# Two token batches instead of three in the expert layer of a two-layer decoder (158 slot tiles instead of 189)

## The chip, the cores and the metric

The kernel runs on one core of a Trainium2 chip. The metric is device time in microseconds (us) of one execution; lower is better. Engines: PE is TensorE (matmuls), PEld its weight load, DVE is VectorE, ACT is ScalarE, POOL is GpSimd, SP is SyncE, which here only issues DMAs.

## The reference

The model is a decoder of two layers on x of 2 x 1024 tokens x 256 values: a Hyena convolution, a cross attention and a slot mixer, then an attention across the two sequences, a second cross attention, and a mixture of experts. After each part stands a layer norm. The change touches the last part alone, which in the reference is:

```python
logits = xf @ gate_weight.T                       # xf: 2048 tokens x 256; 32 experts
scores = sigmoid(logits)
sfc = scores + e_score_correction_bias
group_scores = sfc.reshape(T, 8, 4).max(-1)       # the best 4 of 8 groups stay
masked = where(mask of those groups, sfc, 0)
_, topk_idx = top_k(masked, 6)                    # 6 experts of a token
tw = scores[topk_idx]; tw = tw / tw.sum() * 2.5
for each expert e:                                # I = 128
    g = xf @ gu[e][:I].T;  u = xf @ gu[e][I:].T
    routed += combine[:, e] * ((silu(g) * u) @ dn[e].T)
shared_out = (silu(xf @ shared_gate.T) * (xf @ shared_up.T)) @ shared_down.T
x = layernorm(x + routed + shared_out)
```

## The kernel before

A tile is 128 rows (tokens) of 256 values in float32; the 2048 tokens are 16 token tiles, held in SBUF as `m.X`. The function `experts` (from L1900 on) does the last part. It sorts (token, expert) pairs by expert, so that each **slot tile** of 128 rows belongs to one expert. How many rows an expert gets is known only on the chip, while the program is fixed. So each batch of token tiles gets as many slot tiles as could ever be needed, each expert's last tile being part full: `SLOT_TILES` (L44) is (128 * 6 * n + 32 * 127) // 128 for n token tiles. `BATCHES` (L43) splits the 16 token tiles into 4, 8 and 4, which gives 55 + 79 + 55 = 189 slot tiles. `FIRST` holds where each batch's slot tiles begin (0, 55, 134), `LAST` is the number of the last batch (2), and `pairs` lists (batch, token tile, choice k), by batch, then k, then token tile: 24, 48 and 24 of them.

**Buffers in HBM.** `sorted_rows` (L1844) makes one array `sorted` and one array `outputs` for each batch. `clear_rows` (L1852) fills each `sorted` with zeros, at about 507 to 541 us, during an earlier part of the model.

**Routing.** DVE finds the experts of token tiles 0 to 3 (`route(*BATCHES[0])`), and then those of tiles 4 to 15 in one call (`route(BATCHES[1][0], TILES)`). From the masks, `positions` (L2054) on TensorE counts rows per expert, DVE turns the counts into whole tiles (`count_tiles`, L2248 to 2254), and TensorE adds up the positions of all rows (L2068 a start for each batch, L2071 one matmul for each token tile but the last, over 32 columns for each later token tile of its batch, L2072). `places` (L2256) makes row numbers of them. `owners_of` (L2079) and `own_offsets` (L2274 to 2278) find the expert of each slot tile. `positions` and `owners_of` are called once for batch 0 and once for all later batches together, but `count_tiles`, `places`, `own_tiles` and `own_offsets` once for each batch. Afterwards DVE works out the weights (`weigh`, `share_out`) and begins the loop.

**Scatter.** POOL issues `spread_out` (L1996), one indirect DMA for each pair, 96 in all: it writes the 128 rows of a token tile to their places in `sorted`. In between it multiplies for the shared experts (L1992). Batch 0 is scattered first, then the others.

**The tile loop.** For each slot tile j: SP loads it (`fetch`, L1959 to 1966) into a ring of 6 buffers; TensorE transposes it (`turn_x`, L2115), ACT copies; TensorE multiplies with gate and up weights (L2130); ACT takes silu, DVE multiplies (L2328); TensorE transposes h (L2137), DVE copies it (L2334, `h_copy`); TensorE multiplies with the down weights (L2143); ACT copies the result (L2201) to a ring of 4; SP stores it in `outputs` (`store`, L1968 to 1972). TensorE runs in a software pipeline in which step j transposes tile j + 2 and finishes tile j - 1. SP's order is written out: load j + 6, then store j. The first load of a batch waits until all scatters of this batch have landed:

```python
if j == FIRST[b]:
    sp.wait_ge(spread[b], 16 * TOP_E * (BATCHES[b][1] - BATCHES[b][0]))
if j >= RING:
    sp.wait_ge(x_turned, j - RING + 1)
```

**Gather and sum.** POOL's `bring_back` (L1999 to 2004) issues one indirect DMA for each pair, which fetches its 128 rows from `outputs` into a ring of 8 buffers. Its first gather of a batch waits until every store of that batch has landed. DVE's `take` (L2336 to 2342) adds the rows, times their share, to `m.X`. In the loop DVE makes at most one take for each slot tile, from 12 tiles after the end of a batch on, and only of batches before the last:

```python
if taking < pairs_until(LAST - 1) and j >= FIRST[pairs[taking][0] + 1] + LAG:
    take(taking)
```

After the loop DVE does what is left, in this order; a unit is two token tiles, `units` being their layer norm on DVE and ACT:

```python
for n in range(taking, pairs_until(LAST - 1)):
    take(n)
units(0, BATCHES[LAST][0] // 2)
for n in range(pairs_until(LAST - 1), len(pairs)):
    take(n)
units(BATCHES[LAST][0] // 2, UNITS)
```

SP then writes `out` in four DMAs (L1982), each as soon as its two units are normalised.

Of the kernel before, what the change touches and what calls it, by code (L numbers as in the profile page):

```python
# [39 lines left out]
EXPERTS, GROUPS_E, TOP_GROUPS, TOP_E = 32, 8, 4, 6  # L40
SHARED = 2
ALL_E = EXPERTS + SHARED
BATCHES = ((0, 4), (4, 12), (12, 16))  # L43
SLOT_TILES = tuple((P * TOP_E * (hi - lo) + EXPERTS * (P - 1)) // P for lo, hi in BATCHES)  # L44
RING, STORES, GATHERS, LAG = 6, 4, 8, 12
EMB = 33
# [1805 lines left out]
def clear_rows(sp, m):  # L1852

    sp.wait_ge(m.zeros_set, 1)
    for b in range(len(BATCHES)):
        n = -(-SLOT_TILES[b] // 4)
# [44 lines left out]
def experts(nc, d, m):  # L1901
# [3 lines left out]
    POS, COUNT = 6, 7  # L1905
    LAST = len(BATCHES) - 1
    FIRST = [sum(SLOT_TILES[:b]) for b in range(LAST + 2)]
# [4 lines left out]
    batch_of = lambda j: max(b for b in range(LAST + 1) if FIRST[b] <= j)  # L1912
    pairs = [(b, i, k) for b, (lo, hi) in enumerate(BATCHES) for k in range(TOP_E) for i in range(lo, hi)]
    pairs_until = lambda b: TOP_E * BATCHES[b][1]
    out = d["out"].rearrange("(i p) d -> p i d", p=P)
    with ExitStack() as scope:
# [37 lines left out]
        with nc.Block(no_gpsimd_drain=True) as block:  # L1954
            @block.sync
            def _(sp):
                sp.dma_start(ebias[:, :], rows_of(d["e_bias"])).then_inc(loaded, 16)

                def fetch(j):  # L1959
                    b = batch_of(j)  # L1960
# [3 lines that stand above are left out]
# [524 lines left out]
```

## Time and profile before

| | us |
|---|---|
| median of 3 executions (1065.0 to 1065.87) | 1065.1 |
| the profiled execution, its own time | 1067.48 |
| its span, from the first to the last instruction | 1065.7 |
| TensorE busy | 828.8 |
| first store of a slot tile | 711.64 |
| start of the last stretch, after the last store's issue | 1023.76 |

The profile is of one execution. Times in it count from the start of the span. "PE L2115 x2 ... [0.36 <-DMA ex_xg]" means two instructions of line 2115, before which the engine sat idle 0.36 us and that a DMA released. SPq is the queue of SyncE; its times are those of issuing. The chain is followed back from the last instruction, at each step to what released it. In rows of stretches the busy time of an engine is followed by the number of its instructions in brackets.

### The profile page before, as it was taken

Reading aid. Unit: us, or ns where it says so; the run is one execution under the profiler, and the core shown is the slowest. Engines: PE = TensorE matmul, PEld = TensorE weight load, DVE = VectorE, ACT = ScalarE, POOL = GpSimd, SP = SyncE. Lnnn points to the kernel's source line nnn. Section 1 sums busy time; section 2 is a strip of 40 time slices with the busy share of each in tenths; the row PEclk is TensorE's granted clock in tenths of the full one; section 3 lists DMA queues with packets and bytes.
Section 4 is the critical chain, followed back from the end, with each engine's and each line's share of the span. In section 5 each row is a group of like instructions: output and inputs, shape, how many; then the busy total and the mean of one; then the engine's idle time right before and its main releaser. Section 6 shows DMA issues by size and latency. Waiting matters only on the chain. (4 is left out here: it accounts for less than half of the span.)

```text
span 1065.7 us, 13249 instructions
## 1 busy us (share of the span) xinstructions
PE 828.8 (78%) x3501; PEld 560.5 (53%) x3501; DVE 672.4 (63%) x1569; ACT 410.6 (39%) x988; POOL 422.6 (40%) x354
## 2 busy tenths in 40 slices
PE   7796788508772887865967889899999999999940
PEld 2443333203330664633535665578888788888830
DVE  4897688999889755846896674362223532235574
ACT  5463310321131545324013343135555555555540
POOL 0630537564746300200255102777763400035554
PEclk9898989858995998979997988999999999999975
DMA  7000000000020051000994380248876755567753
GB/s 260 1 1 15 1 0 1 1 0 0 1 79 5 26 173 45 1 0 23 397 411 190 146 365 17 84 157 262 266 246 206 221 158 163 158 208 236 235 173 113
DMA packets 88832, 134.38 MB, mean 126 GB/s; under 512 B 14104, under 2 KB 72280, under 8 KB 87482
## 3 DMA queue, kind: packets, MB, share of 16 engines
q1 hardware_dynamic: 79026, 107.92, 29.7%
q0 software_dynamic: 9216, 25.18, 7.5%
q8 instruction: 33, 0.54, 0.2%
q10 hardware_dynamic: 520, 0.43, 0.1%
q14 instruction: 37, 0.30, 0.1%
HBM read 68.87 MB, written 64.62 MB: 125 GB/s over the span
## 5 line engine op out<-in xcount | busy, mean ns | idle before, releaser
L2130 PE MATMUL PS<-EW,ex_xgT 128*128 x756 | 196.1, 382 | 2.3 <-issue 1.8
L2334 DVE COPY IV<-PS 128x128 f32<-128x128 f32 x189 | 55.1, 292 | 195.2 <-PE PS L2137 194.0
L2004 POOL DMA_INDIRECT FW<-outputs,ex_row x96 | 91.6, 954 | 171.0 <-DMA outputs<-zeros 103.1
L2130 PEld LDWEIGHTS PS<-EW,ex_xgT 128*128 128x128 f32 x756 | 128.9, 190 | 14.8 <-issue 4.6
L2143 PE MATMUL PS<-EW,IV 128*128 x378 | 113.0, 381 | 0.0
L1996 POOL DMA_INDIRECT sorted<-X,ex_row x96 | 94.7, 986 | 29.2 <-issue 28.2
L2201 ACT ACTIVATE zeros<-PS 128x256 f32<-128x256 f32 x189 | 72.6, 384 | 50.5 <-PE PS L2143 50.0
L2195 ACT ACTIVATE IV<-PS 128x128 f32<-128x128 f32 x189 | 52.5, 278 | 86.7 <-PE PS L2130 86.7
L2115 PE MATMUL PS<-ident,ex_xg 128*128 128x128 f32 x378 | 72.7, 274 | 2.0 <-DMA ex_xg<-sorted 1.2
L2189 ACT ACTIVATE ex_xgT<-PS 128x256 f32<-128x256 f32 x189 | 71.4, 378 | 2.7 <-PE PS L2115 2.7
L2143 PEld LDWEIGHTS PS<-EW,IV 128*128 128x128 f32 x378 | 57.1, 191 | 14.3 <-issue 0.3
L2115 PEld LDWEIGHTS PS<-ident,ex_xg 128*128 128x128 f32 x378 | 52.1, 141 | 23.7 <-DMA ex_xg<-sorted 5.2
L249 PE MATMUL PS<-FW,ident 128*128 128x512 f32 x12 | 11.0, 1075 | 61.6 <-DVE cv_sums L452 34.5
L827 ACT ACTIVATE cv_z<-PS 128x512 f32<-128x512 f32 x32 | 16.9, 598 | 106.3 <-PE PS L777 67.4
L2328 DVE TENSOR_TENSOR IV<-IV,PS 128x128 f32<-128x128 f32 x189 | 52.9, 280 | 0.0
L2137 PE MATMUL PS<-ident,IV 128*128 128x128 f32 x189 | 51.6, 273 | 0.5 <-DVE IV L2328 0.3
L868 POOL TENSOR_TENSOR cv_t<-cv_t 128x512 f32<-128x512 f32 x16 | 23.6, 1476 | 67.3 <-DVE cv_t L921 67.3
L331 PE MATMUL PS<-ident,X 128*128 128x128 f32 x160 | 26.3, 299 | 27.8 <-DVE X L309 17.4
L567 PE MATMUL PS<-XT,pj_w 128*128 128x512 f32 x96 | 46.5, 641 | 0.0
L2342 DVE SCALAR_TENSOR_TENSOR X<-FW,ex_share,X 128x256 f32<-128x256 f32 x80 | 37.8, 479 | 12.8 <-DMA FW<-outputs,ex_row 12.8
L667 DVE SCALAR_TENSOR_TENSOR pj_taps<-pj_padded,cols,pj_taps 128x2048 f32<-128x2048 f32 x12 | 40.4, 3370 | 6.7 <-ACT pj_taps L647 6.5
L921 DVE TENSOR_TENSOR cv_t<-PS,cv_hs 128x512 f32<-128x512 f32 x64 | 39.3, 679 | 8.1 <-PE PS L777 8.1
(394 smaller groups left out, 1743.4 us busy)
## 6 DMA issues: line engine op xcount, KB each, us to landing
ex_xg<-sorted SPq DMA_DIRECT2D x189, 128.0 KB, 2.8
outputs<-zeros SPq DMA_DIRECT2D x189, 128.0 KB
sorted<-zeros SPq DMA_DIRECT2D x2, 7168.0 KB, 40.1
EW<-in_experts SPq DMA_DIRECT2D x8, 1536.0 KB, 19.7
sorted<-zeros SPq DMA_DIRECT2D x1, 10240.0 KB, 45.8
XT<-in_xT SPq DMA_DIRECT2D x4, 512.0 KB, 8.6
X<-in_x SPq DMA_DIRECT2D x4, 512.0 KB, 5.3
out<-X SPq DMA_DIRECT2D x4, 512.0 KB, 3.1
```

Of the source, the lines that this page charges most:

```text
L567: ins = t.matmul(m.PS[:, n % 4, :], W[:, k, c * P:(c + 1) * P], m.XT[:, k, g * BANK:(g + 1) * BANK], start=k == 0, stop=k == KD - 1)
L1996: pool.indirect_dma_start(m.sorted[b][:, :], bass.IndirectOffsetOnAxis(ap=row[:, i, k:k + 1], axis=0), m.X[:, i, :], None).then_inc(spread ...
L2004: pool.indirect_dma_start(YG[:, n % GATHERS, :], None, m.outputs[b][:, :], bass.IndirectOffsetOnAxis(ap=row[:, i, k:k + 1], axis=0)).then_ ...
L2115: ins = t.transpose(m.PS[:, XB + j % 2, k * P:(k + 1) * P], XG[:, j % RING, k * P:(k + 1) * P], m.ident[:, :])
L2130: ins = t.matmul(m.PS[:, GB + j % 2, 0:D], XGT[:, j % 2, k, :], weights_of(j, k * D), start=k == 0, stop=k == KD - 1)
L2137: t.transpose(m.PS[:, TB + j % 2, 0:P], HG[:, j % 2, :], m.ident[:, :]).then_inc(h_turned, 1)
L2143: t.matmul(m.PS[:, DB + j % 2, 0:D], HGT[:, j % 2, :], weights_of(j, 2 * D), start=True, stop=True).then_inc(downed, 1)
L2189: a.activation(XGT[:, j % 2, :, :], m.PS[:, j % 2, 0:KD * P].rearrange("p (k t) -> p k t", k=KD), ACT.Copy).then_inc(x_ready, 1)
L2195: a.activation(SG[:, j % 2, :], m.PS[:, 2 + j % 2, 0:P], ACT.Silu).then_inc(silued, 1)
L2201: a.activation(Y[:, j % STORES, :], m.PS[:, 6 + j % 2, 0:D], ACT.Copy).then_inc(y_ready, 1)
L2328: v.tensor_tensor(HG[:, j % 2, :], SG[:, j % 2, :], m.PS[:, 2 + j % 2, P:2 * P], ALU.mult).then_inc(h_ready, 1)
L2334: v.tensor_copy(HGT[:, j % 2, :], m.PS[:, 4 + j % 2, 0:P]).then_inc(hT_ready, 1)
```

## The change

The middle and the last batch become one batch of 12 token tiles. The slot tiles are 55 + 103 = 158, `LAST` is 1, `FIRST` is (0, 55, 158), and there are 24 and 72 pairs. Every other line is as it was; what is made from these constants follows (buffers, waits, loops).

```diff
-BATCHES = ((0, 4), (4, 12), (12, 16))
+BATCHES = ((0, 4), (4, 16))
 SLOT_TILES = tuple((P * TOP_E * (hi - lo) + EXPERTS * (P - 1)) // P for lo, hi in BATCHES)
```

## Rows read from the trace of the kernel before

**Rows 1.** The page: busy us of TensorE (share of the span) and the other engines.

```profile
PE 828.8 (78%) x3501; PEld 560.5 (53%) x3501; DVE 672.4 (63%) x1569; ACT 410.6 (39%) x988; POOL 422.6 (40%) x354
```

**Rows 2.** Stretches, end of the loop and after it: busy us by engine, clock, DMA share, GB/s.

```profile
935.00:1024.00 89.00, 87.83 (x471) 71.51 (x469) 43.85 (x153) 50.21 (x159) 45.40 (x48) 1.00 0.73 223
1024.00:1066.00 42.00, 0.00 (x0) 0.00 (x0) 24.25 (x83) 7.98 (x18) 23.42 (x24) 0.51 0.43 131
```

**Rows 3.** Chain that ended last, around the end of the tile loop.

```profile
1023.76 1.74 DMA outputs<-zeros
1025.93 0.94 POOL FW L2004
```

**Rows 4.** Copies of h (L2334, one per tile), counted in one stretch.

```profile
709.50:972.80 263.30, 46.10 (x158) 1.00 0.68 211
```

**Rows 5.** Timeline of SP: loads (L1966) and stores (L1972) of tiles.

```profile
791.60 0.35 SPq L1966 DMA_DIRECT2D ex_xg<-sorted  x1
...
935.39 0.32 SPq L1972 DMA_DIRECT2D outputs<-zeros  x1
...
972.05 0.32 SPq L1972 DMA_DIRECT2D outputs<-zeros  x1
...
973.68 0.32 SPq L1972 DMA_DIRECT2D outputs<-zeros  x1
...
1015.69 8.38 SPq L1972 DMA_DIRECT2D outputs<-zeros  x7
```

**Rows 6.** Timeline: routing tables on DVE, POOL and TensorE, 684 to 688 us.

```profile
684.37 0.21 DVE L2254 TENSOR_SCALAR ex_tiles<-ex_tiles 32x128 bf16<-32x128 f32 x1
...
684.86 1.77 DVE L2254 TENSOR_SCALAR ex_tiles<-ex_tiles 32x128 bf16<-32x128 f32 x1
685.26 1.27 POOL L1992 TENSOR_TENSOR FW<-FW,IV 128x512 f32<-128x512 f32 x1
...
686.68 0.28 PE L2068 MATMUL PS<-ex_below,ex_tiles 32*128 32x256 bf16 x1 [2.71 <-DVE ex_tiles L2254]
...
686.89 0.58 PE L2071 MATMUL PS<-ex_mask,ones 128*128 128x224 bf16 x7
```

**Rows 7.** Timeline of DVE: owners of the tiles, and the first product of the loop.

```profile
693.39 0.35 DVE L2278 TENSOR_SCALAR ex_owner<-PS 1x79 int32<-1x79 f32 x2 [2.38 <-PE PS L2083]
...
708.85 0.29 DVE L2328 TENSOR_TENSOR IV<-IV,PS 128x128 f32<-128x128 f32 x1
```

**Rows 8.** Timeline of POOL: the last scatter of rows to sorted.

```profile
792.77 0.96 POOL L1996 DMA_INDIRECT sorted<-X,ex_row  x1 [0.30 <-issue]
```

**Rows 9.** Scatters (L1996) and loads (ex_xg): us from issue to landing, least, median, most.

```profile
DMA to landing us min/median/max: 2.4/2.4/3.4
...
DMA to landing us min/median/max: 2.0/2.8/4.2
```

**Rows 10.** Timeline of TensorE: the transposition of tile 55.

```profile
795.43 0.38 PE L2115 MATMUL PS<-ident,ex_xg 128*128 128x128 f32 x2
```

**Rows 11.** Timeline after the loop: POOL gathers (L2004), DVE sums (L2342) and norms (L288, L309).

```profile
1024.88 0.75 DVE L288 BATCH_NORM_STATS2 ln_st<-X 128x6 f32<-128x256 f32 x2
...
1034.37 0.41 DVE L309 TENSOR_SCALAR X<-X,ln_rstd,ln_shift 128x256 f32<-128x256 f32 x1
...
1039.14 0.95 POOL L2004 DMA_INDIRECT FW<-outputs,ex_row  x1 [0.30 <-issue]
...
1055.40 0.95 POOL L2004 DMA_INDIRECT FW<-outputs,ex_row  x1 [0.30 <-issue]
...
1058.14 0.48 DVE L2342 SCALAR_TENSOR_TENSOR X<-FW,ex_share,X 128x256 f32<-128x256 f32 x1 [0.78 <-DMA FW<-outputs,ex_row]
1058.66 0.75 DVE L288 BATCH_NORM_STATS2 ln_st<-X 128x6 f32<-128x256 f32 x2
...
1061.61 0.41 DVE L309 TENSOR_SCALAR X<-X,ln_rstd,ln_shift 128x256 f32<-128x256 f32 x1
```

**Rows 12.** Gathers of the last 42 us: xcount, busy us, mean ns, idle before them.

```profile
L2004 POOL DMA_INDIRECT FW<-outputs,ex_row x24 | 23.4, 976 | 12.6 <-issue 6.4 <-DMA outputs<-zeros 5.6 <-DVE X L2342 0.6
```

## The prediction

> **What bounds the kernel now.** I began with the page: TensorE is busy for 828.8 of 1065.7 us [rows 1], so the first question is where work for it disappears and what runs when it doesn't. The stretches answer that [rows 2]. From 935 to 1024 us, inside the tile loop, it is busy for 87.83 of 89 us at a granted clock of 1.00 (2.4 GHz): the loop is TensorE's. From 1024 to 1066 us it does nothing, and POOL issues 24 gathers. The chain of waits shows the hand-over [rows 3]: the last store of a slot tile is issued at 1023.76, it lands, and POOL's first gather of the last batch starts at 1025.93. From there on POOL is the chain. So the change trades slot tiles (TensorE's price) against gathers that can't start before the loop is over (POOL's price). SP's timeline gives the first price: two neighbouring stores lie 973.68 - 972.05 = 1.63 us apart [rows 5]. The timeline after the loop gives the second: gathers start at 1039.14 and at 1055.40 with 12 between them, so 16.26 / 13 = 1.251 us each [rows 11].
>
> **The loop, less 51.8 us.** DVE copies h once for each slot tile, and up to 972.80 us there are 158 copies [rows 4]; the store that follows the last of them is the one at 973.68 [rows 5]. This is where a loop of 158 tiles would be. Its last seven stores would go faster, as those from 1015.69 on did: 8.38 us from the first issue to the end of the seventh, whose own issue takes 0.32, so 8.06 us for six steps, against 6 x 1.63 = 9.8 [rows 5]. That is 1.7 us off, and the last store comes at 972.0 instead of 1023.8: 51.8 us less for 31 tiles.
>
> **Gathers beside the loop, less 0.4 us.** 48 gathers leave the loop; they used DMA engines beside tiles 134 to 188. From 935.39 to 973.68 lie 38.29 us for 23 tiles [rows 5], 0.8 us more than 23 x 1.63. I take half of it as theirs, with 0 and 0.8 as bounds. POOL and DVE aren't needed there otherwise, so the work that leaves them saves nothing more.
>
> **Routing tables, less 1.5 us.** Today DVE counts tiles for two late batches. The first count's last instruction takes 0.21 us at 684.37, the second's takes 1.77 at 684.86, and TensorE goes on only at 686.68 [rows 6]. With one late batch the wait ends after the first count, at 684.58 plus some 0.05: 2.05 us less. Against it stand more columns in the position matmuls. Within the old batches there were 28 + 6 blocks of 32 columns, now there are 66. Seven matmuls with 28 blocks take 0.58 us [rows 6], so 32 more cost 0.02 each, 0.6 us. Net 1.5 us, bounds 0 and 2.1. It is on the path: TensorE's shared-expert matmuls, the owners at 693.39 and the shares follow each other up to DVE's first product of the loop at 708.85 [rows 7]. One rule speaks against this. The long instruction started 0.40 us before POOL's product (685.26, 1.27 us) and ended 0.10 after it [rows 6]; it looks held by POOL. The Trainium skill, SBUF — State Buffer, section "Who interferes with whom", says of the port pair that DVE and POOL share that whoever issues first gets it for the whole instruction and the other is blocked. By that rule an instruction that began ahead of POOL's product shouldn't be held by it, so the hold would come from POOL's scatter and could catch the remaining count too; the sum would then lose its 1.5 us. The first count ran beside a scatter in 0.21 us, so I keep the gain.
>
> **A new wait in the middle, plus 2.6 us.** The first load of batch 1 (tile 55) used to wait for 48 scatters; now it waits for all 72, whose order and number in front don't change. The last one starts at 792.77 [rows 8] and lands 2.4 us later [rows 9], at 795.2. SP issued this load at 791.60 [rows 5], so it becomes 3.6 us late. A load takes 2.8 us to land [rows 9], and TensorE transposes tile 55 at 795.43 [rows 10], so it had 1.0 us to spare: 2.6 us of stall, once. The scatters move with the routing tables, so both sides shift alike. Behind the waiting load stand the store of tile 49 and the loads of 56 on; that store is 3 us late, and its buffer is asked for again only four tiles (6.5 us) later, so it adds nothing. Bounds: 0 (the scatters finish ahead) and 5.0 (the latest landings, 3.4 and 4.2 us [rows 9], in place of 2.4 and 2.8). The 24 sums of batch 0 stay where they are, from tile 67 on.
>
> **The tail, plus 66.3 us.** 72 gathers in place of 24 run after the loop: 48 x 1.251 = 60.0 us more. DVE is no bound: one sum takes 0.48 us [rows 11]. Today's 23 steps, 1025.93 to 1055.40, take 29.47 us [rows 3, 11], 0.7 more than 23 x 1.251; the extra lies where six units of norm and a rush of sums run beside the gathers. Afterwards two units are normalised there, before the first gather has landed, so I take 0.3 of that off (bounds: 0.7 off, and 1.5 on if the mean pace of 1.281 holds for all 72). At the end six units wait for the last sum instead of two: 1024.88 to 1034.37 is 9.49 us for six, 1058.66 to 1061.61 is 2.95 for two [rows 11], so 6.5 us more. The rest of the end (2.74 us for the last gather, the last `out` DMA) stays.
>
> **The sum.** -51.8 - 0.4 - 1.5 + 2.6 + 60.0 - 0.3 + 6.5 = +15.1 us. The last store comes at 972.0 - 0.4 - 1.5 + 2.6 = 972.7, the last gather starts at about 1064, and the span is 1080.8. The profiled execution's own time was 1067.5, 1.8 above its span and 2.4 above the median; I put the difference on the median, 1065.1 + 15.1 = 1080.2. A difference within 0.2% (2 us) is about what a measurement can't tell from none. Cleared rows (32 tiles of zeros fewer) cost nothing: nothing waits for them in time.
>
> **Rivals.**
> *Cheap gathers (faster).* The tail grows by 71 steps of a price that I read off 24. If a long run of gathers went below 1.251 - 15.1 / 71 = 1.04 us each, the change would win. POOL is busy for only 0.976 of each [rows 12], 0.95 in most, and 0.30 lies between them; if the next instruction overlapped that gap, 71 x 0.30 = 21.3 us would go, giving 1058.9. Against it: the same gap stands before each of the gathers from 1039.14 to 1055.40 [rows 11]. The Trainium skill, DMA: Bandwidth & Descriptors, section "Anatomy of one DMA — SWDGE (gpsimd) path", leans further: one can emit a lot of descriptors before the incremental cost shows. By that rule the DMA engines would set the pace; busy for 0.43 of the last 42 us [rows 2], they spend at most 0.75 us on a gather, which would give 71 x 0.50 = 35.5 us off, 1044.7. The 24 gathers in a row already go at POOL's pace, so I give the rival 3%, whichever price it takes.
> *A heavier middle or tail (slower still).* The wait at tile 55 reaches its upper bound, the table gain vanishes, and the gathers keep 1.281 us: 15.1 + 2.4 + 1.5 + 1.8 = 20.8, giving 1085.9, or more if the longer run slows further. 13%.
> *A hidden middle.* The scatters end before the load is due and the tail keeps its bare pace: 15.1 - 2.6 - 0.4 - 0.6 - 0.4 = 11.1, giving 1076.2. 10%.
> *No net change.* It would need all three of a price of 1.04 us and the rest as forecast, a coincidence: 1%. That the change doesn't do what it says is excluded by the formula for slot tiles.
>
> **How the numbers follow.** My forecast has 73%. The range goes from the hidden middle to the heavier tail, 1076.3 to 1085.5. Slower by over 0.2%: 73 + 13 + 10 = 96%; same 1%; faster 3%.
>
> **What would show it.** Right: 158 copies of h; 72 gathers after the loop at 1.25 us steps, a last store near 973; SP's load of tile 55 released by a scatter and one idle spell of 2 to 3 us on TensorE there; TensorE's positions starting at about 684.6; six units after the last sum. Wrong: gathers of the tail closer than 1.04 us (then it is faster), a step that falls to DVE's sums or waits for landings, or a loop whose step isn't 1.63.

## The result, and the profile after

| | us |
|---|---|
| before, median of 4 (1064.23 to 1065.87) | 1065.05 |
| after, median of 4 (1076.39 to 1079.18) | 1077.63 |
| ratio | 1.012, 95% interval 1.010 to 1.014 |
| profiled execution of after, its own time and span | 1076.39, 1074.6 |

The change makes the kernel 12.6 us slower; 15.1 us were forecast. The first section of the page of after holds the busy row, which answers to [rows 1]:

```profile
PE 771.6 (72%) x3219; PEld 514.9 (48%) x3219; DVE 661.6 (62%) x1500; ACT 380.9 (35%) x895; POOL 421.3 (39%) x354
...
L2004 POOL DMA_INDIRECT FW<-outputs,ex_row x96 | 90.8, 946 | 179.8 <-DMA outputs<-zeros 137.0
L2334 DVE COPY IV<-PS 128x128 f32<-128x128 f32 x158 | 46.1, 292 | 174.2 <-PE PS L2137 174.2
```

TensorE has 57.2 us less work and h is copied 158 times, so the tiles did go. But the 96 gathers (L2004) now stand behind idle spells that sum to 179.8 us, and stores account for 137.0 of them; the page of before has 171.0 and 103.1.

Where the time went is best read in stages. The code ahead of the expert layer is the same, yet that layer begins at 644.27 us before and at 641.43 after (in the ten runs below between 640.7 and 644.2). That spread is none of the change's. So I measure from SP's load of `ex_ebias` (L1957), the first instruction of the layer:

| us | before | after | difference | forecast |
|---|---|---|---|---|
| load of ex_ebias to first store | 67.4 | 64.9 | -2.5 | -1.5 |
| first to last store | 312.1 | 260.3 | -51.8 | -49.6 |
| last store to the end | 41.9 | 107.9 | +66.0 | +66.2 |
| sum | 421.4 | 433.2 | +11.8 | +15.1 |

(Each entry is rounded by itself.)

**The loop and the hand-over.** SP's timeline of after shows two neighbouring stores, and then the last seven:

```profile
955.11 0.32 SPq L1972 DMA_DIRECT2D outputs<-zeros  x1
...
956.74 0.32 SPq L1972 DMA_DIRECT2D outputs<-zeros  x1
...
958.36 8.62 SPq L1972 DMA_DIRECT2D outputs<-zeros  x7
```

The step is 1.63 us as before [rows 5], and the last store is issued at 958.36 + 8.62 - 0.32 = 966.66. The chain of waits goes on from there as it did in [rows 3]:

```profile
966.66 1.68 DMA outputs<-zeros
...
969.07 0.94 POOL FW L2004
```

**The tail.** One row of stretches, from the last store's issue on (columns as in [rows 2]), and the ends of POOL's and DVE's timelines:

```profile
966.98:1074.60 107.62, 0.00 (x0) 0.00 (x0) 46.01 (x122) 7.74 (x18) 68.03 (x72) 0.50 0.36 110
```

```profile
1056.53 0.94 POOL L2004 DMA_INDIRECT FW<-outputs,ex_row  x1 [0.30 <-issue]
1057.78 0.95 POOL L2004 DMA_INDIRECT FW<-outputs,ex_row  x1 [0.31 <-issue]
...
1060.55 0.48 DVE L2342 SCALAR_TENSOR_TENSOR X<-FW,ex_share,X 128x256 f32<-128x256 f32 x1 [0.29 <-DMA FW<-outputs,ex_row]
1061.07 0.75 DVE L288 BATCH_NORM_STATS2 ln_st<-X 128x6 f32<-128x256 f32 x2
...
1070.56 0.41 DVE L309 TENSOR_SCALAR X<-X,ln_rstd,ln_shift 128x256 f32<-128x256 f32 x1
```

TensorE does nothing for 107.62 us. From 969.07 to 1057.78 POOL takes 71 steps of 1.249 us, each with the same 0.30 us gap as in [rows 11]. The sums hide between them, and the norms of six units stand open behind the last sum: 1070.56 - 1061.07 = 9.49 us, where two units took 2.95 [rows 11].

**The middle.** SP's timeline around the load of tile 55 (L1966), and the chain through it:

```profile
786.40 0.32 SPq L1972 DMA_DIRECT2D outputs<-zeros  x1
790.58 0.32 SPq L1966 DMA_DIRECT2D ex_xg<-sorted  x1
790.95 0.42 SPq L1972 DMA_DIRECT2D outputs<-zeros  x1
```

```profile
787.22 3.34 DMA sorted<-X,ex_row
...
790.58 1.91 DMA ex_xg<-sorted
...
792.53 0.44 PE PS L2115 x2
```

The load that followed a store at once in [rows 5] now waits for the last scatter. TensorE stands still for one spell in front of tile 55. In its timeline this is the bracket of 1.70 us:

```profile
792.53 0.44 PE L2115 MATMUL PS<-ident,ex_xg 128*128 128x128 f32 x2 [1.70 <-DMA ex_xg<-sorted]
```

**The routing tables.** The timeline of after, which answers to [rows 6, 7]:

```profile
681.54 0.21 DVE L2254 TENSOR_SCALAR ex_tiles<-ex_tiles 32x128 bf16<-32x128 f32 x1
...
681.81 0.33 PE L2068 MATMUL PS<-ex_below,ex_tiles 32*128 32x384 bf16 x1 [0.67 <-DVE ex_tiles L2254]
...
682.07 1.08 PE L2071 MATMUL PS<-ex_mask,ones 128*128 128x352 bf16 x11
682.43 1.29 POOL L1992 TENSOR_TENSOR FW<-FW,IV 128x512 f32<-128x512 f32 x1
...
683.36 3.70 PE L2038 MATMUL PS<-XT,EW 128*128 128x512 f32 x8
...
688.83 1.42 DVE L2285 TENSOR_SCALAR ex_den<-ex_den 128x16 f32<-128x16 f32 x1
688.94 1.27 POOL L1992 TENSOR_TENSOR FW<-FW,IV 128x512 f32<-128x512 f32 x1
```

and of before, rows that the prediction didn't use, first of TensorE's and DVE's timelines, then of POOL's, then of stretches:

```profile
688.34 4.87 PE L2038 MATMUL PS<-XT,EW 128*128 128x512 f32 x8
...
695.10 0.62 DVE L2285 TENSOR_SCALAR ex_den<-ex_den 128x16 f32<-128x16 f32 x1
```

```profile
694.42 1.26 POOL L1992 TENSOR_TENSOR FW<-FW,IV 128x512 f32<-128x512 f32 x1 [2.91 <-ACT IV L2166]
```

```profile
688.00:690.00 2.00, 2.00 (x8) 1.05 (x7) 1.62 (x11) 0.00 (x0) 1.68 (x2) 0.50 0.37 131
690.00:692.00 2.00, 2.00 (x5) 0.91 (x4) 0.94 (x8) 0.00 (x0) 1.20 (x2) 0.82 0.18 66
```

TensorE's wait for DVE is 0.67 us instead of 2.71 [rows 6]. With it went something that the forecast doesn't have. After the long wait the granted clock of before was 0.50, the 1.2 GHz level, and the eight matmuls that follow took 4.87 us. In after they took 3.70, and the four stretches of 2 us from 681 to 689 all show 1.00. That is 1.2 us more. The other way went L2285. It now runs beside a product of POOL that began 0.11 us later, and takes 1.42 us instead of 0.62. In before it ran beside one too, which had begun 0.68 us earlier. In both it ends 0.04 us after the product.

### The profile page after: what moved, and what is told of

It is laid out like the page before. It is cut to its first block and busy times, and to the rows that moved or that the text cites. A ratio compares the mean times of both kernels' runs of the same rounds, so it can differ in the third digit from the quotient of the medians.

```text
span 1074.6 us, 12077 instructions
## 1 busy us (share of the span) xinstructions
PE 771.6 (72%) x3219; PEld 514.9 (48%) x3219; DVE 661.6 (62%) x1500; ACT 380.9 (35%) x895; POOL 421.3 (39%) x354
## 5 line engine op out<-in xcount | busy, mean ns | idle before, releaser
L2130 PE MATMUL PS<-EW,ex_xgT 128*128 x632 | 163.6, 381 | 2.2 <-ACT ex_xgT L2189 1.3
L2004 POOL DMA_INDIRECT FW<-outputs,ex_row x96 | 90.8, 946 | 179.8 <-DMA outputs<-zeros 137.0
L2334 DVE COPY IV<-PS 128x128 f32<-128x128 f32 x158 | 46.1, 292 | 174.2 <-PE PS L2137 174.2
L2130 PEld LDWEIGHTS PS<-EW,ex_xgT 128*128 128x128 f32 x632 | 107.8, 190 | 12.3 <-issue 4.0
L1996 POOL DMA_INDIRECT sorted<-X,ex_row x96 | 94.8, 988 | 29.1 <-issue 28.2
L2143 PE MATMUL PS<-EW,IV 128*128 x316 | 94.5, 381 | 0.0
L2201 ACT ACTIVATE zeros<-PS 128x256 f32<-128x256 f32 x158 | 60.7, 384 | 42.3 <-PE PS L2143 42.3
L2195 ACT ACTIVATE IV<-PS 128x128 f32<-128x128 f32 x158 | 43.9, 278 | 72.0 <-PE PS L2130 72.0
L2342 DVE SCALAR_TENSOR_TENSOR X<-FW,ex_share,X 128x256 f32<-128x256 f32 x80 | 38.6, 483 | 46.0 <-DMA FW<-outputs,ex_row 46.0
L2115 PE MATMUL PS<-ident,ex_xg 128*128 128x128 f32 x316 | 60.7, 274 | 3.0 <-DMA ex_xg<-sorted 2.8
L2189 ACT ACTIVATE ex_xgT<-PS 128x256 f32<-128x256 f32 x158 | 59.7, 378 | 4.0 <-PE PS L2115 3.8
L2143 PEld LDWEIGHTS PS<-EW,IV 128*128 128x128 f32 x316 | 47.7, 191 | 12.0 <-issue 0.3
L2328 DVE TENSOR_TENSOR IV<-IV,PS 128x128 f32<-128x128 f32 x158 | 44.2, 280 | 0.8 <-issue 0.2
```

The lines of the kernel that those rows point to most:

```text
L1996: pool.indirect_dma_start(m.sorted[b][:, :], bass.IndirectOffsetOnAxis(ap=row[:, i, k:k + 1], axis=0), m.X[:, i, :], None).then_inc(spread ...
L2004: pool.indirect_dma_start(YG[:, n % GATHERS, :], None, m.outputs[b][:, :], bass.IndirectOffsetOnAxis(ap=row[:, i, k:k + 1], axis=0)).then_ ...
L2115: ins = t.transpose(m.PS[:, XB + j % 2, k * P:(k + 1) * P], XG[:, j % RING, k * P:(k + 1) * P], m.ident[:, :])
L2130: ins = t.matmul(m.PS[:, GB + j % 2, 0:D], XGT[:, j % 2, k, :], weights_of(j, k * D), start=k == 0, stop=k == KD - 1)
L2143: t.matmul(m.PS[:, DB + j % 2, 0:D], HGT[:, j % 2, :], weights_of(j, 2 * D), start=True, stop=True).then_inc(downed, 1)
L2189: a.activation(XGT[:, j % 2, :, :], m.PS[:, j % 2, 0:KD * P].rearrange("p (k t) -> p k t", k=KD), ACT.Copy).then_inc(x_ready, 1)
```

## The experiments

My theory after the result is that four separate things add up: tiles at TensorE's pace (1.63 us each), gathers behind the last store at POOL's pace (1.25 us each), one wait at tile 55, and a shorter wait in the routing. The main rivals are a tail that lasts long for another reason than the gathers' number, and a loss that comes from one big batch as such. The first kernel was after itself once more:

> The changed kernel once more, as the base of the runs beside it. Exchange theory (a slot tile costs TensorE 1.65 us, a gather behind the loop costs POOL 1.25 us): 1077 to 1079 us, 12 to 14 above before. The stages ahead of the expert layer run unchanged code, so their start-to-end time (first instruction to the load of ebias, L1957) should scatter by some us between executions of either kernel. Rival (fewer zeros written make the earlier stages faster): that time would be shorter than before's 644.3 in this run too, near 641.4.

It gave 1079.53 us against 1065.27 of before, ratio 1.013 (1.011 to 1.015). The expert layer began at 643.0 us, not near 641.4; so the rival that fewer zeros shorten the stages in front falls. This is the yardstick for r1 to r3, which ran beside it. r4 to r7 ran together at another time, r8 and r9 at a third, each set beside its own runs of before (1065.89 and 1067.97).

All stages in one table, in us. "Routing" runs from the load of ex_ebias to the first store. The three columns after "loop" (first to last store) are what the loop lost in tiles 0 to 56, 91 to 120 and 120 to 150, i.e. the time between these stores less 1.6275 a tile, the pace of undisturbed stretches. r6 has none, since its batches end at other tiles:

| | median | ratio | routing | loop | 0-56 | 91-120 | 120-150 | tail |
|---|---|---|---|---|---|---|---|---|
| before | 1065.05 | | 67.4 | 312.1 | 1.4 | 1.0 | 1.1 | 41.9 |
| after | 1077.63 | 1.012 | 64.9 | 260.3 | 3.9 | 0.0 | 0.0 | 107.9 |
| r0 after again | 1079.53 | 1.013 | 65.7 | 261.4 | 5.0 | 0.5 | 0.0 | 107.9 |
| r1 24 gathers | 1018.48 | 0.956 | 64.8 | 259.7 | 3.8 | 0.0 | 0.4 | 48.0 |
| r2 60 scatters | 1074.66 | 1.009 | 64.8 | 256.4 | 0.6 | 0.3 | 0.1 | 108.0 |
| r3 early norms | 1071.96 | 1.006 | 64.8 | 261.0 | 5.7 | 0.1 | 0.2 | 101.1 |
| r4 25 more tiles | 1119.30 | 1.051 | 64.9 | 301.0 | 4.3 | 0.0 | 0.3 | 108.1 |
| r5 one count | 1063.04 | 0.998 | 65.8 | 310.6 | 2.4 | -0.1 | 1.0 | 41.6 |
| r6 halves | 1074.96 | 1.009 | 99.3 | 256.9 | | | | 74.7 |
| r7 small last batch | 1060.96 | 0.995 | 66.0 | 312.8 | 2.4 | 0.0 | 0.2 | 38.4 |
| r8 same batches, plain | 1079.00 | 1.011 | 67.4 | 312.5 | 2.6 | 0.0 | 0.1 | 56.2 |
| r9 POOL first | 1056.89 | 0.989 | 64.8 | 314.5 | 2.6 | 0.0 | 0.1 | 32.1 |

### r1: 24 gathers in the tail instead of 72

```diff
     pairs_until = lambda b: TOP_E * BATCHES[b][1]
+    brought = [p for p in pairs if p[0] < LAST or p[2] < 2]
```

with `brought` in place of `pairs` in POOL's gathers and DVE's sums.

> Two batches, but only the first 2 of the 6 choices of the last batch are gathered and summed (24 gathers behind the loop instead of 72; the output lacks 4 of 6 experts for 12 token tiles). Exchange theory: 48 x 1.25 = 60.0 us less than the changed kernel, so 1077.6 - 60.0 = 1017.6, and the gathers still 1.25 us apart. Rival (a run of gathers is paced by the DMA engines, busy for 0.36 of the tail, or by landings of 2.7 us that overlap): the 48 cost clearly less than 50 us or more than 65.

1018.48 us, 61.05 less than r0. The tail is 48.0 us where r0 has 107.9 and before, also with 24 gathers, 41.9. So the 48 gathers cost 59.9 us, and the 6.1 us that remain against before are the four units more behind the last sum, less a little, because no gather of this tail is slowed as three in before's were. Both terms of the tail stand apart and have their forecast size (60.0, and 6.2 net). That the tail is long for another reason falls.

### r4: 25 more slot tiles

```diff
 SLOT_TILES = tuple(...)
+SLOT_TILES = (SLOT_TILES[0], SLOT_TILES[1] + 25)
```

> Two batches, but 128 slot tiles for the last one in place of 103 (25 more, mostly of zero rows, computed as all others). Exchange theory: 25 x 1.65 = 41.3 us more than the changed kernel, 1118.9. Rival (part of a tile's time hides beside DMA or POOL work): less than 38 us.

1119.30 us, 39.8 more than r0 and 41.7 more than the first runs of after. In the profile the loop is 40.7 us longer than that of after, 1.63 a tile, and the tail is the same 108.1. Tiles added to the loop leave the tail as it is. With r1 this settles the trade: 31 tiles give 51 us, 48 gathers and four units take 66.

### r2: what the wait at tile 55 costs

```diff
-                        sp.wait_ge(spread[b], 16 * TOP_E * (BATCHES[b][1] - BATCHES[b][0]))
+                        sp.wait_ge(spread[b], 16 * (TOP_E - (b == LAST)) * (BATCHES[b][1] - BATCHES[b][0]))
...
-                        if p[0] == b:
+                        if p[0] == b and p[2] < TOP_E - 1:
```

> Two batches, but the last batch's sixth choice is not scattered (12 scatters fewer; its rows hold zeros), so that all scatters land some 15 us before the load of tile 55 is due. Theory (the wait at tile 55 costs its idle spell): 1.9 to 2.9 us less than the changed kernel, no gap in SP's stores at tile 49. Rival (later waits in the loop absorb it, the loop being also held by late loads): no difference. Second rival (scatters beside the loop slow its loads): more than 4 us less.

1074.66 us, 4.9 less than r0, which ran beside it, and 3.0 less than the first runs of after; 1.9 to 2.9 were expected. Against r0 the expectation missed, and the number is that of the second rival, that scatters beside the loop slow it. SP's timeline shows that no load waits any more. Here are the last store and load of the stretch up to 786 us:

```profile
785.07 0.32 SPq L1972 DMA_DIRECT2D outputs<-zeros  x1
785.81 0.32 SPq L1966 DMA_DIRECT2D ex_xg<-sorted  x1
```

The gain is larger than the stall. The column 0-56 shows where it lies: it is 3.8 to 5.7 us in the five kernels in which the load waits for 72 late scatters, 1.4 to 2.6 where it waits for 48 or 60 of the 72, and 0.6 here, where 12 scatters are gone altogether. What a kernel loses in front of tile 55, while scatters still run, shortens its stall later, because tile 55 can't start before POOL's last scatter has landed in any case: r0 lost 1.2 us in tiles 0 to 48 and 3.8 in 48 to 56, r1 3.6 and 0.3. So the stall alone isn't the price. The price is the whole column: +2.5 us in the two profiles (1.4 to 3.9), and about 1.8 when the medians of the groups are compared (before, r5, r7, r8, r9: 2.4; after, r0, r1, r3, r4: 4.3). The other 1.8 us, from 2.4 to the 0.6 here, aren't a wait for scatters. Whether the scatters themselves cause them stays open: r6 has 38 scatters beside its first 29 tiles and lost nothing there.

### r3: the last batch's norms inside the tail

```diff
+    pairs = [p for p in pairs if p[0] < LAST] + [(LAST, i, k) for u in range(BATCHES[LAST][0] // 2, UNITS) for k in range(TOP_E) for i in (2 * u, 2 * u + 1)]
...
-                for n in range(pairs_until(LAST - 1), len(pairs)):
-                    take(n)
-                v.wait_ge(taken, len(pairs))
-                units(BATCHES[LAST][0] // 2, UNITS)
+                for u in range(BATCHES[LAST][0] // 2, UNITS):
+                    for at in range(2 * TOP_E):
+                        take(n)
+                        n += 1
+                        if at == 1 and u > BATCHES[LAST][0] // 2:
+                            scaled(u - 1)
+                    v.wait_ge(taken, n)
+                    norm_sum(v, dve, m, s, u, None)
+                scaled(UNITS - 1)
```

> Two batches; the last batch's pairs go by two token tiles at a time, and each unit is normalised as soon as its twelve sums are done, beside the gathers of the next. Exchange theory: the five units that stood behind the last sum leave the end, 5 x 1.63 = 8.2 us less than the changed kernel, 1069.5; the gathers keep 1.25 us. Rival (DVE's norms hold POOL's gathers, as the bumps to 1.19 and 1.28 us before suggested): up to 3 us of that come back.

1071.96 us, 7.6 less than r0. The tail is 101.1 instead of 107.9 us, 6.8 us less, where 8.2 were expected. So most of the units' term can be had back by another order of the sums. Part of what is missing shows in the timelines of POOL and DVE: some gathers now take longer.

```profile
988.57 0.95 POOL L2005 DMA_INDIRECT FW<-outputs,ex_row  x1 [0.30 <-DVE X L2343]
989.67 0.41 DVE L309 TENSOR_SCALAR X<-X,ln_rstd,ln_shift 128x256 f32<-128x256 f32 x1
989.82 1.08 POOL L2005 DMA_INDIRECT FW<-outputs,ex_row  x1 [0.30 <-issue]
...
992.33 0.48 DVE L2343 SCALAR_TENSOR_TENSOR X<-FW,ex_share,X 128x256 f32<-128x256 f32 x1 [1.78 <-DMA FW<-outputs,ex_row]
992.45 1.18 POOL L2005 DMA_INDIRECT FW<-outputs,ex_row  x1 [0.30 <-issue]
```

Seven of the 72 gathers are slowed, by 0.9 us together, out of the 1.4 that are missing. Each of them began while DVE was in an instruction: five in the last step of a norm (L309), the two slowest (1.18 and 1.20 us) in a sum. The later that instruction ended, the longer the gather took: 1.08 us where it ended 0.26 us into the gather, 1.18 where it ended 0.36 in. That fits before's mean step of 1.281 us, which stood as a bound: three of its 24 gathers took 1.06 to 1.28 us, one of them begun in an L309 and two in sums. (L2005 and L2343 are L2004 and L2342 of before, a line further down.)

### r5: one count for both late batches, in the kernel before

```diff
-                for b in LATE:
-                    count_tiles(b)
+                count_late()
```

`count_late` makes the three instructions of `count_tiles` for both batches at once, into a bf16 array of 32 x 256.

> The kernel before (three batches), with the tile counts of both late batches made by one set of three DVE instructions instead of two sets. Theory (the second count was held by POOL, and TensorE, left idle, lost its clock): TensorE's positions start about 2 us earlier after the masks, and the eight matmuls behind them take 3.7 us instead of 4.87; 1.5 to 3 us less than before. Rival (the lock falls on the remaining count, which starts at the same place): no difference, the count's last instruction still takes over 1 us.

1063.04 us, ratio 0.998 (0.997 to 0.999). Most of the change's routing gain is to be had without the change. The timeline and two stretches:

```profile
681.03 0.28 DVE L2262 TENSOR_SCALAR ex_tiles<-ex_tiles 32x256 bf16<-32x256 f32 x1
...
681.37 0.28 PE L2068 MATMUL PS<-ex_below,ex_tiles 32*128 32x256 bf16 x1 [0.83 <-DVE ex_tiles L2262]
...
682.74 3.70 PE L2038 MATMUL PS<-XT,EW 128*128 128x512 f32 x8
```

```profile
684.00:686.00 2.00, 2.00 (x6) 0.76 (x4) 1.31 (x10) 0.00 (x0) 1.39 (x3) 1.00 0.18 66
686.00:688.00 2.00, 2.00 (x11) 1.41 (x10) 1.34 (x4) 1.08 (x2) 1.70 (x2) 1.00 0.37 131
```

The instruction does the work of both L2254 in 0.28 us; it isn't held. TensorE waits 0.83 us, and its clock stays at 1.00 (2.4 GHz). The eight matmuls take 3.70 us again. So a wait of 2.71 us brought the 1.2 GHz level in before, and waits of 0.67 and 0.83 us, with the same work around them, didn't. r8 has both counts again, the wait of 2.70 and a clock of 0.50 behind it; in the nine other runs the wait is at most 0.83 us and the clock there is 1.00.

Wait and clock together gave 3.1 us. The same instruction as L2285 took back 0.8, as in after, and the first product of the loop comes 2.4 us earlier than in before (2.6 in after). But the whole stage is only 1.6 us shorter. The missing 0.8 us lies between that product and the first store, and it isn't this edit's: r0 lost it too, and r7. In all three the clock fell there, after a wait of 1.17 to 1.27 us for the first load. The same four matmuls take 1.91 us in r0 and 1.03 in after (a row of each timeline, and a stretch of r0):

```profile
704.47 1.91 PE L2130 MATMUL PS<-EW,ex_xgT 128*128 x4
```

```profile
702.09 1.03 PE L2130 MATMUL PS<-EW,ex_xgT 128*128 x4
```

```profile
704.00:706.00 2.00, 2.00 (x7) 1.67 (x6) 1.24 (x2) 0.66 (x2) 1.55 (x2) 0.50 0.66 235
```

In after and r9 the wait at this place was 1.11 and 1.29 us, and the clock stayed at 1.00. So its length alone doesn't decide, and the same kernel (after and r0) comes out both ways.

### r6: two batches of 8

```diff
-BATCHES = ((0, 4), (4, 16))
+BATCHES = ((0, 8), (8, 16))
...
-                    for p in first[(n - 3) * 4:(n - 2) * 4]:
+                    for p in first[(n - 3) * 8:(n - 2) * 8]:
```

The second edit puts eight scatters of the first batch between two products of POOL instead of four.

> Two batches of 8 and 8 token tiles: 79 + 79 = 158 slot tiles, 48 scatters ahead of the loop instead of 24, 48 gathers behind it instead of 72. Exchange theory: against the changed kernel the loop starts 24 x 1.265 = 30.4 us later, the tail is 24 x 1.25 = 30.0 shorter, two end units fewer save 3.3 us, the wait at the first tile of the second batch vanishes (1.9): 1077.6 + 30.4 - 30.0 - 3.3 - 1.9 = 1072.8, give or take 3. Rival (the front is hidden beside the shared experts): 30 us less, 1045 or so.

1074.96 us, 2.2 above the expected 1072.8. There are 158 slot tiles again, and with 48 gathers the tail falls to 74.7 us. But the first load waits for 24 more scatters and for the routing of four more token tiles, so the first store comes 34.4 us later than in after, at 99.3. Two batches put the same POOL work either ahead of the loop or behind it; neither of the two splits wins it back.

### r8: a small last batch, and nothing else

```diff
-BATCHES = ((0, 4), (4, 12), (12, 16))
+BATCHES = ((0, 4), (4, 14), (14, 16))
```

> The kernel before with the batches (0,4), (4,14), (14,16) and nothing else: 55 + 91 + 43 = 189 slot tiles as before, but only 12 gathers that must wait for the last store. Theory (what matters are the gathers that POOL still has to issue when the last store has landed, not the batches as such): DVE takes one sum per tile from 12 tiles after the middle batch on, so some 31 of the middle batch's 60 in the loop, POOL is at most 8 ahead, and 60 - 31 - 8 = 21 are left; with the last 12 that makes 33 gathers after the loop instead of 24, 9 x 1.25 = 11 us more, less 1.5 us because one unit instead of two waits for the last sum: 1073 to 1077 us. Rival (it is only the size of the last batch that counts): 12 gathers fewer behind the last store, 15 us less and the unit: about 1049 us.

1079.00 us against 1067.97 beside it: 2 us above the expected range, but before itself was 2.9 us up in this set. As a difference it is 11.0 us, where the same working gives 9.5 (11 for the gathers, 1.5 off for the unit). Only 12 gathers have to wait for the last store, and still the tail is 14.3 us longer. The timelines of DVE and POOL show where: DVE's one sum a tile has left 33 gathers for the tail, as worked, and then, which the working did not have, all of DVE's norms but the last unit's stand ahead of the last batch's sums.

```profile
1057.66 0.95 POOL L2004 DMA_INDIRECT FW<-outputs,ex_row  x1 [0.30 <-issue]
...
1062.30 0.41 DVE L309 TENSOR_SCALAR X<-X,ln_rstd,ln_shift 128x256 f32<-128x256 f32 x1
1062.63 0.88 DVE L2342 SCALAR_TENSOR_TENSOR X<-FW,ex_share,XT 128x256 f32<-128x256 f32 x2
...
1063.38 0.95 POOL L2004 DMA_INDIRECT FW<-outputs,ex_row  x1 [4.77 <-DVE X L2342]
```

POOL has filled its ring of 8 and stands for 4.77 us. The rival, that only the last batch's size counts, falls.

### r7: the same batches, and sums that keep up with POOL

r8's batches, r5's one count, and in the loop up to two sums a tile, from 8 tiles after the batch on:

```diff
-                    if taking < pairs_until(LAST - 1) and j >= FIRST[pairs[taking][0] + 1] + LAG:
-                        take(taking)
-                        taking += 1
+                    for _ in range(2):
+                        if taking < pairs_until(LAST - 1):
+                            b = pairs[taking][0]
+                            if j >= FIRST[b + 1] + 8 + 0.78 * (taking - (pairs_until(b - 1) if b else 0)):
+                                take(taking)
+                                taking += 1
```

After the loop the norms of batch 0 come first, then the leftover sums of the middle batch, then its norms with two of the last sums between each.

> Three batches of 4, 10 and 2 token tiles (189 slot tiles), one set of counts as in the run beside it, up to two sums for each slot tile beside the loop, started 8 tiles after a batch's end and then at 0.78 tile each, and behind the loop the norms between the last sums. Exchange theory: fewer gathers are left behind the loop (12 of the last batch and 10 or so of the middle one instead of 24), the end has one unit instead of two: behind the loop 33 us instead of 42, and 2 us off the tables: 1053 to 1056. Rival (two sums for a tile on DVE delay h, or gathers at full pace delay loads, so that the loop pays): 1060 or more.

1060.96 us, ratio 0.995 (0.994 to 0.997): faster than both kernels, but 5 us short of what was expected. The number is that of the rival, but not for its reason: the loop takes 312.8 us, 0.6 more than in before. The tail is 38.4 us, and POOL's timeline in it has a hole and a long gather (L2350 is the sum there and in r9):

```profile
1022.57 0.95 POOL L2004 DMA_INDIRECT FW<-outputs,ex_row  x1 [0.30 <-issue]
1025.45 0.95 POOL L2004 DMA_INDIRECT FW<-outputs,ex_row  x1 [1.93 <-DVE X L2350]
1026.70 2.07 POOL L2004 DMA_INDIRECT FW<-outputs,ex_row  x1 [0.30 <-DVE X L2350]
```

DVE was at the norms of batch 0 while POOL's ring was full. Then came DVE's burst of eight sums, from 1024.70 to 1027.95 us. One gather beside it took 0.95 us, the next 2.07.

### r9: POOL never waits

```diff
-                            if j >= FIRST[b + 1] + 8 + 0.78 * (taking - (pairs_until(b - 1) if b else 0)):
+                            if j >= FIRST[b + 1] + 5 + 0.78 * (taking - (pairs_until(b - 1) if b else 0)):
...
-                units(0, ready)
                 for n in range(taking, pairs_until(LAST - 1)):
                     take(n)
```

and the norms of batch 0 join the others between the last sums.

> The kernel r7_small_last_tuned with two changes of order on DVE: the middle batch's sums begin 5 instead of 8 tiles after its end, and after the loop its leftover sums come before any norm, so that POOL's ring of 8 never blocks it; the norms of units 0 to 6 stand between the last 12 sums. Theory (POOL's gathers are the chain of the end): the two waits of POOL there (1.9 and 2.1 us) go, and up to 3 gathers (3.8 us) move into the loop, so the tail falls from 38.4 to 31 to 34 us; the loop may lose up to 1 us to more gathers beside it: 1054 to 1058 us. Rival (DVE is the bound of the end, since its norms and sums there take 7 x 1.5 + 20 x 0.48 us and more with waits): no less than 1060 us.

1056.89 us, ratio 0.989 (0.988 to 0.991) against before: 11 us faster than before in this set, where after was 12.6 slower in its own. The tail is 32.1 us. POOL's timeline from the last store (1023.49) on:

```profile
1024.52 0.95 POOL L2004 DMA_INDIRECT FW<-outputs,ex_row  x1 [0.30 <-DVE X L2350]
1025.77 0.94 POOL L2004 DMA_INDIRECT FW<-outputs,ex_row  x1 [0.30 <-DVE X L2350]
...
1043.49 1.02 POOL L2004 DMA_INDIRECT FW<-outputs,ex_row  x1 [0.30 <-issue]
1044.81 0.95 POOL L2004 DMA_INDIRECT FW<-outputs,ex_row  x1 [0.31 <-issue]
```

From 1024.52 to 1044.81 there are 16 steps of 1.268 us, without a hole. POOL's pace sets the tail up to there, as the theory has it. Behind it DVE does. From the last gather's start to the end of DVE's last instruction are 7.11 us, and DVE is busy for 6.39 of them. In before they were 6.62, with two units behind the last sum instead of one, and a unit is worth some 1.5. So some 2 us are left there. The loop is 1.8 us longer than r7's; more gathers now run beside it, but no run separates that cause.

## Why the prediction was right, and where its sizes were off

**Sign and mechanism: right.** The trade of TensorE's price against POOL's came out as worked, and r1 and r4 each showed one side alone at its forecast price. The sum came out 2.5 us too high, and its smaller terms missed by up to 1.0 us each.

**The loop, -51.8.** 31 tiles go at 1.63 us. r4 has the same price for 25 tiles added (1.63). That the whole stage from the first to the last store also measures -51.8 is chance: it holds the wait at tile 55 too, and small losses of before's loop that are gone.

**The tail, +66.3.** +66.0 in the profiles. The gathers kept 1.249 us over 71 steps, so the forecast of a pace read off 24 held for 72. Cheap gathers fall, in both versions: the 0.30 us gap didn't close, and the DMA engines, busy for 0.36 of the tail, never set the pace. So the rule of the Trainium skill, DMA: Bandwidth & Descriptors, section "Anatomy of one DMA — SWDGE (gpsimd) path", that many descriptors can be emitted before the incremental cost shows, doesn't carry over to these gathers of 128 rows. Each costs POOL 0.95 us and 0.30 us from the first on.

**The wait at tile 55, +2.6.** +2.5 in the two profiles, about 1.8 between the medians of the two groups. The idle spell was 1.70 us in after and 1.92 in r0, shorter than the "2 to 3 us" that were to show. The rest lay in front of it (r2). The step put the whole price on one stall; it was right in the sum and not in the place. The hidden middle falls.

**Routing tables, -1.5: mis-sized.** It was -2.5 in after, and -1.7 in r0, whose clock fell at the start of the loop (r5); up to the loop's first product both gained 2.6. The wait gave 2.04 of the forecast 2.05. The clock gave 1.2 that nobody had counted, although the row with 0.50 stood in the trace of before. The new columns cost less than the forecast 0.6: from the start of L2068 to that of the shared experts' matmuls it took 1.55 us, against 1.66 before and 1.37 in r5, whose clock didn't fall. That is 0.2 us for the columns, because L2068, L2072 and L2076 now come once instead of twice. L2285's hold took 0.8 back. The rule on the shared port pair was weighed as a threat to this term (Trainium skill, SBUF — State Buffer, section "Who interferes with whom"); the page says it of DVE instructions in the modes that use both ports, and no run here shows the mode of these. The threat didn't come true: the remaining count took 0.21 us beside a scatter. But the hold on L2285 has the same pattern as that on the count before. In after it started 0.11 us ahead of POOL's product, in before 0.68 us behind it, and both times it ended 0.04 after it. By the rule the product should have been held in after; it took 1.27 us, as all of POOL's products do (1.26 to 1.29 in every run). r6 shows the instruction without a product beside it. There it took 0.17 us, although a scatter ran beside it:

```profile
690.01 0.17 DVE L2285 TENSOR_SCALAR ex_den<-ex_den 128x16 f32<-128x16 f32 x1
```

So it is POOL's product that goes with the hold, whichever of the two began first. Why DVE gives way in both orders stays open.

**Gathers beside the loop, -0.4: mis-sized.** Tiles 134 to 150, with 13 gathers beside them, lost 0.6 us in before and 1.0 in r5, the two kernels that gather here for a middle batch of 48 pairs. The kernels with 5 gathers or none there lost 0.0 to 0.2. So the whole 0.8 that the step's row showed belonged to the gathers, and the step should not have halved it. A further 1.5 us came from tiles 91 to 134, which the change doesn't touch and where no gather runs. There the profiled execution of before lost 1.5, its twin r5 nothing, the others at most 0.6 (r6, which gathers there, left out). That part is the spread of one execution and no effect.

**The sum.** Forecast +15.1. The profiles gave +11.8 in the expert layer; of the 3.3 us between, 1.0 lie in the routing, 2.2 in the loop, 0.2 in the tail (each rounded by itself). The medians gave +12.6 and, in r0's set, +14.3. The 1.0 in the routing is the clock (1.2) and the cheaper columns (0.4) less L2285's hold (0.8), to within 0.2 us. In the loop 0.4 are the gathers beside it and 1.5 the spread of before's one execution. The rest is within what one execution differs from another. The median, 1077.63, lies nearer to the hidden middle's 1076.2 than to the forecast 1080.2, but what that rival says did not happen: the load did wait. (The ends of the range, 1076.3 and 1085.5, are 0.1 and 0.4 off the two rivals' own sums; nothing hangs on it.)

## What to carry to other kernels

Before merging batches to save padding, write down for each engine what it may do only after the last one's end. Here a tile saved was worth 1.63 us, and a gather moved behind the loop cost 1.25, so saving 31 tiles for 48 gathers was lost by arithmetic from two rows. The same two rows point the other way, to a last batch as small as can be. But that pays only if the consumer keeps the ring empty: the same batches gave +11 us with DVE's old order (r8) and -11 us with one that lets POOL run (r9, with r5's count in it).

## What was unexpected of the hardware

- **A wait can cost more than its length.** TensorE waited 2.71 us in before, and then ran at a granted clock of 0.50. With waits of 0.67 (after) and 0.83 us (r5) it stayed at 1.00. Eight matmuls took 4.87 us in the first case and 3.70 in the others. Waits of some 1.2 us at the start of the loop brought the 0.50 in r0, r5 and r7 and not in after and r9, and it cost 0.8 us.
- **DVE and POOL slow each other in both directions.** POOL's gathers of 0.95 us took up to 1.20 when they began inside a norm's last step or a sum of DVE (r3), and one took 2.07 inside a burst of sums (r7). DVE's L2285 took 0.17 us by itself (r6), 0.62 (before) and 1.42 (after) beside a product of POOL, and the product was never longer for it.
- **A long run of gathers stays at one pace.** 71 steps at 1.249 us, with no drift and no wait for landings.
